# Penalty threshold search: seven tiles regrouped from four groups into two that span ScalarE and VectorE

## The chip, the cores and the metric

The kernel runs as one program on all 8 cores of one Trainium2 chip. A core has TensorE (matmuls), VectorE (DVE), ScalarE (ACT), GpSimd (POOL) and SyncE (SP, which issues the DMAs); each runs its own queue in order, and they meet through semaphores. The metric is the device time in microseconds of the slowest core. The kernel before took 1019.78 us (median of three runs, 1017.39 to 1019.87).

## The reference

Two transformer-like layers on an input of 2 x 1024 x 128. The part of concern stands in the first attention. It builds a penalty FF from the first head's scores, and each query row keeps only the 203 past keys of lowest penalty (and itself):

```python
S_shifted = jnp.roll(S, 1, axis=-2).at[:, 0, :].set(0.0)
FF = jnp.cumsum(S_shifted, axis=-2)
att = att - FF[:, None]
memory_budget = max(1, int(T * ratio))              # 204 of 1024
FF_mod = jnp.where(causal[None], FF, jnp.inf)
sorted_idx = jnp.argsort(FF_mod, axis=-1)
eff_k = jnp.minimum(memory_budget - 1, i + 1)
sel = i[None, :] < eff_k[:, None]
keep = keep.at[..., sorted_idx].set(sel) | jnp.eye(T)
att = jnp.where(keep[:, None], att, neg_inf)
y = jax.nn.softmax(att, axis=-1) @ v
```

The mixture of 16 small experts that is added to this attention (`y = silu(x w_gate) * (x w_up) @ w_down`, weighted by a top-8 gate) does not depend on the penalties, and the kernel computes it at the same time as the search.

## The kernel before, in words

The program is a row of stages, each a block in which every engine has a queue of its own; at a block's end all engines of the core meet. The order is: norm, penalty, experts (with the search), attention, project, delta, and twice a window layer with an MLP. The change is in the experts stage (`experts_stage`, L434) and its helper class `Selection` (L261).

**The search.** `pen` holds the penalties as float32, 8 tiles of 128 query rows; tile t has 128 x (t + 1) key columns. Tile 0 needs no search; tiles 1 to 7 do. For every row the kernel finds the threshold by bisection over the bit pattern of a non-negative float: a candidate `cand` (int32, read as float32 under the name `candf`) starts with bit 30 set, and for each of 31 bits the kernel counts how many of the row's penalties lie below it, compares with the wanted number, and clears or keeps the bit and sets the next. One bit must be finished before the same tile's next bit is counted.

**A count** is one pass over a tile. On ScalarE (`act_count`, L288) it is an activation with the function Sign and bias `candf`, with an accumulator output into one column of `count`; on VectorE (`dve_count`, L314) it is a tensor_scalar with is_lt and an accumulator output. The trace shows an accumulator output as an instruction of its own behind the count (ACTIVATION_READ_ACCUMULATOR, DVE_READ_ACCUMULATOR). The trace calls the junk output of a count `yT`.

**An update** (`dve_update`, L319) runs on VectorE on a few columns, one for each tile: L329 compares `count` with `want` into `few`, L334 makes the bit mask `biti` out of it, L338 xors it into `cand`. Each of the three needs the result of the one ahead of it, and waits for it by a semaphore.

**The groups.** ScalarE counts tile 7 as the group ACT_1 and tiles 6, 5, 2 as the group ACT_2; VectorE counts tile 4 as DVE_1 and tiles 3, 1 as DVE_2. `dve_bit` (L341) writes VectorE's order for one bit: count DVE_1; update ACT_1 of this bit and DVE_2 of the bit before, as a pair whose steps are interleaved (L329, L329, L334, L334, L338, L338); count DVE_2; update DVE_1 and ACT_2, again as an interleaved pair. ScalarE's order for one bit (L524 to L528) is tile 7, then 6, 5, 2, with a silu of the experts ahead of them in some bits.

**The experts** go through in 18 steps n, placed at bits 2, 3, 5, 6, 8, ... 29 by `step_at` (L452). A step is: three matmul groups (L552 to L555), a silu on ScalarE (L522), two multiplications on VectorE (L470, L471, "elementwise", placed between the first update of the bit and the count of DVE_2), one more matmul group (L560).

**The end.** After bit 30, `dve_finish` (L350) updates DVE_2 once more, counts each of the tiles that ScalarE had counted once more on VectorE (L359, with is_le), and corrects their thresholds by three short operations (L364, L365, L367). Then the block ends and the attention stage begins (on VectorE at L419, on TensorE at L645).

Of the kernel before, what the change touches and what calls it, by code (L numbers as in the profile page):

```python
# [10 lines left out]
ALU = mybir.AluOpType  # L11
ACT = mybir.ActivationFunctionType
# [4 lines left out]
P = 128  # L17
# [238 lines left out]
def joff(t):  # L256

    return P * t * (t + 1) // 2


class Selection:  # L261
# [3 lines left out]


    BITS = 31
    ACT_1, ACT_2, DVE_1, DVE_2 = GROUPS = [[7], [6, 5, 2], [4], [3, 1]]
    ON_ACT = GROUPS[:2]
    COLUMN = {t: i for i, t in enumerate(sum(GROUPS, []))}  # L270
    FIRST_STEPS = 2

    def __init__(self, nc, m, step, cand_ready, act_counted):
        self.nc, self.m, self.step = nc, m, step
        self.cand_ready = dict(zip(map(tuple, self.GROUPS), cand_ready))
        self.act_counted = dict(zip(map(tuple, self.ON_ACT), act_counted))
        self.steps = 0

    def columns(self, group):
        return slice(self.COLUMN[group[0]], self.COLUMN[group[-1]] + 1)  # L280

    def act_count(self, act, group, bit):
        nc, m = self.nc, self.m
        act.wait_ge(self.cand_ready[tuple(group)], bit + 1)
        for t in group:
            i = self.COLUMN[t]

            nc.scalar.activation(m.junk[:, joff(t):joff(t) + P * (t + 1)], m.pen[:, t, 0:P * (t + 1)], ACT.Sign,  # L288
                                 bias=m.candf[:, i:i + 1], scale=-1.0,
                                 accum_out=m.count[:, i:i + 1]).then_inc(self.act_counted[tuple(group)], 1)  # L290

    def act_bit(self, act, bit):
        for group in self.ON_ACT:
            self.act_count(act, group, bit)

    def add(self, ins):
        ins.then_inc(self.step, 1)
# [3 lines left out]
    def dve_start(self, dve):  # L301
        nc, m = self.nc, self.m
        n = self.add(nc.vector.memset(m.few[:], float(2 ** (self.BITS - 1))))
        dve.wait_ge(self.step, n)
        for group in self.GROUPS:
            c = self.columns(group)
            nc.vector.tensor_copy(m.cand[:, c], m.few[:, c]).then_inc(self.cand_ready[tuple(group)], 1)

    def dve_count(self, dve, group, bit):
        nc, m = self.nc, self.m  # L310
        dve.wait_ge(self.cand_ready[tuple(group)], bit + 1)
        for t in group:
            i = self.COLUMN[t]
            n = self.add(nc.vector.tensor_scalar(m.junk[:, joff(t):joff(t) + P * (t + 1)], m.pen[:, t, 0:P * (t + 1)],  # L314
                                                 m.candf[:, i:i + 1], 0.0, ALU.is_lt, ALU.add,
                                                 accum_out=m.count[:, i:i + 1]))
        return n

    def dve_update(self, dve, groups):  # L319

        nc, m = self.nc, self.m
        done = []
        for group, bit, counted in groups:
            c = self.columns(group)
            if counted is None:
                dve.wait_ge(self.act_counted[tuple(group)], len(group) * (bit + 1))
            else:
                dve.wait_ge(self.step, counted)
            done.append(self.add(nc.vector.tensor_tensor(m.few[:, c], m.count[:, c], m.want[:, 0, c], ALU.is_ge)))  # L329
        for k, (group, bit, _) in enumerate(groups):  # L330
            c = self.columns(group)
            value, following = float(2 ** (self.BITS - 1 - bit)), float(2 ** (self.BITS - 2 - bit)) if bit < self.BITS - 1 else 0.0
            dve.wait_ge(self.step, done[k])
            done[k] = self.add(nc.vector.tensor_scalar(m.biti[:, c], m.few[:, c], value, following, ALU.mult, ALU.add))  # L334
        for k, (group, bit, _) in enumerate(groups):
            c = self.columns(group)
            dve.wait_ge(self.step, done[k])
            nc.vector.tensor_tensor(m.cand[:, c], m.cand[:, c], m.biti[:, c],  # L338
                                    ALU.bitwise_xor).then_inc(self.cand_ready[tuple(group)], 1)

    def dve_bit(self, dve, bit, between=None):  # L341

        n = self.dve_count(dve, self.DVE_1, bit)
        self.dve_update(dve, [(self.ACT_1, bit, None)] + ([(self.DVE_2, bit - 1, self.last)] if bit else []))
        if between:
            between()
        self.last = self.dve_count(dve, self.DVE_2, bit)
        self.dve_update(dve, [(self.DVE_1, bit, n), (self.ACT_2, bit, None)])

    def dve_finish(self, dve):  # L350
        nc, m = self.nc, self.m
        self.dve_update(dve, [(self.DVE_2, self.BITS - 1, self.last)])


        for group in self.ON_ACT:
            dve.wait_ge(self.cand_ready[tuple(group)], self.BITS + 1)
            for t in group:
                i = self.COLUMN[t]
                n = self.add(nc.vector.tensor_scalar(m.junk[:, joff(t):joff(t) + P * (t + 1)], m.pen[:, t, 0:P * (t + 1)],  # L359
                                                     m.candf[:, i:i + 1], 0.0, ALU.is_le, ALU.add,  # L360
                                                     accum_out=m.count[:, i:i + 1]))
        c = slice(0, sum(map(len, self.ON_ACT)))
        dve.wait_ge(self.step, n)
        dve.wait_ge(self.step, self.add(nc.vector.tensor_tensor(m.few[:, c], m.count[:, c], m.want[:, 1, c], ALU.is_lt)))  # L364
        dve.wait_ge(self.step, self.add(nc.vector.tensor_tensor(m.few[:, c], m.few[:, c], m.candf[:, c], ALU.mult)))  # L365

        self.add(nc.vector.scalar_tensor_tensor(out=m.candf[:, c], in0=m.few[:, c], scalar=1.5 * 2.0 ** -24,  # L367
                                                in1=m.candf[:, c], op0=ALU.mult, op1=ALU.add))


class Dropping:
# [62 lines left out]
def experts_stage(nc, m, packs):  # L434
# [5 lines left out]

    with signals(nc, "pack0 pack1 sq_ready root_ready dv logits_ready scores_ready topk_step combT_turned "
                     "combT_ready gates_ready silu_ready hidden_ready used_pack out_done out_ready "
                     "select_step cand_act1 cand_act2 cand_dve1 cand_dve2 act_counted1 act_counted2") as (
            pack0, pack1, sq_ready, root_ready, dv, logits_ready, scores_ready, topk_step, combT_turned,
            combT_ready, gates_ready, silu_ready, hidden_ready, used_pack, out_done, out_ready,
            select_step, cand_act1, cand_act2, cand_dve1, cand_dve2, act_counted1, act_counted2):
        pack_sem = [pack0, pack1]
        nloop = PACKS // 2
        sel = Selection(nc, m, select_step, [cand_act1, cand_act2, cand_dve1, cand_dve2], [act_counted1, act_counted2])
# [1795 lines left out]
def shape_constants():  # L2245

    i = np.arange(P)
    r, c = i[:, None], i[None, :]
    f = lambda z: np.ascontiguousarray(z, dtype=np.float32)
    tiles = np.array(sorted(Selection.COLUMN, key=Selection.COLUMN.get))  # L2250
# [105 lines left out]
```

## Time and profile before

| what | value |
|---|---|
| median of 3 runs | 1019.78 us (1017.39 to 1019.87) |
| profiled execution: span of the slowest core (core 3), the only time the profile gives for it | 1016.8 us |
| spans of the eight cores in it | 1007.4 to 1016.8 us |
| TensorE busy | 854.2 us (84%) |
| VectorE busy | 639.6 us (63%) |
| ScalarE busy | 472.2 us (46%) |
| GpSimd busy | 140.0 us (14%) |

The span runs from the first to the last instruction of a core. The median of the runs is 2.98 us above the profiled span. Busy shares are means over stages with different limits. In the profile's slices of 25.4 us each, those from 76 to 178 us show ScalarE at 9 tenths or more and VectorE too, while TensorE has 6 to 9 tenths; this is the search. TensorE's granted clock is 0.7 to 0.8 of full speed there.

### The profile page before, as it was taken

The numbers are of one execution on the slowest core, as the hardware profiler recorded it, in microseconds if no ns is written. First come the engines' busy times: TensorE is split into PE (matmuls) and PEld (weight loads), VectorE is DVE, ScalarE is ACT, GpSimd is POOL, SyncE is SP. The second block draws the span as 40 slices with busy tenths as digits, with TensorE's granted clock in tenths as the row PEclk, the third lists the DMA queues.
The fourth block names the chain that finished last, engine by engine and source line by source line (L and its number), as shares of the span: only waits on it lengthen the run. The fifth ranks groups of instructions, "written<-read, shape, count | busy, mean of one in ns | idle before, by whom it ended". The sixth has DMA issues, their size and how long they took to land. (4 is left out here: it accounts for less than half of the span.)

```text
span 1016.8 us, 15007 instructions; the slowest of 8 cores (1007.4 to 1016.8 us)
## 1 busy us (share of the span) xinstructions
PE 854.2 (84%) x5059; PEld 582.6 (57%) x5059; DVE 639.6 (63%) x1972; ACT 472.2 (46%) x1095; POOL 140.0 (14%) x116
## 2 busy tenths in 40 slices
PE   4859787667999999999999755999999966876895
PEld 2423222244666666666666443988888953763684
DVE  4459999889555555555555177688788724645452
ACT  1069999743555565555655053122211014533452
POOL 1300000254000000000000004122233003302320
PEclk9977878678999999999999975899999956878787
DMA  5000000000000000000000001000000000002000
GB/s 118 9 22 21 22 21 11 1 8 2 8 2 8 2 8 9 2 9 1 9 1 2 0 1 67 1 1 1 2 1 1 1 0 26 1 1 92 0 1 6
DMA packets 10859, 12.70 MB, mean 12 GB/s; under 512 B 3136, under 2 KB 8128, under 8 KB 10784
## 3 DMA queue, kind: packets, MB, share of 16 engines
q1 hardware_dynamic: 10784, 11.75, 4.0%
q8 instruction: 41, 0.67, 0.3%
q14 instruction: 34, 0.28, 0.1%
HBM read 11.61 MB, written 0.13 MB: 12 GB/s over the span
## 5 line engine op out<-in xcount | busy, mean ns | idle before, releaser
L663 PE MATMUL ps<-kT,qT 128*128 128x512 f32 (+3 forms) x384 | 150.8, 506 | 10.0 <-DVE nmax L763 8.0
L763 DVE CUSTOM_DVE_ANT_0 prob<-ps,pen 128x256 f32<-128x256 f32 (+7 forms) x128 | 96.5, 757 | 79.5 <-PE ps L663 76.8
L850 ACT ACTIVATE prob<-prob,nmax 128x256 f32<-128x256 f32 (+7 forms) x128 | 98.7, 771 | 40.6 <-DVE nmax L763 38.3
L288 ACT ACTIVATE yT<-pen,cand 128x1024 bf16<-128x1024 f32 (+1 forms) x124 | 114.1, 924 | 0.6
L683 PE MATMUL ps<-ident,prob 128*128 128x128 f32 x576 | 89.6, 283 | 5.0 <-ACT pT L862 2.7
L663 PEld LDWEIGHTS ps<-kT,qT 128*128 128x128 f32 x384 | 64.8, 198 | 46.1 <-issue 31.3
L700 PEld LDWEIGHTS ps<-pT,v 128*64 128x64 f32 x1152 | 63.3, 138 | 45.0 <-issue 43.8
L683 PEld LDWEIGHTS ps<-ident,prob 128*128 128x128 f32 x576 | 66.2, 143 | 34.5 <-issue 26.9
L700 PE MATMUL ps<-pT,v 128*64 128x128 f32 x1152 | 78.4, 281 | 7.7 <-DVE pT L775 4.5
L862 ACT ACTIVATE pT<-ps 128x512 f32<-128x512 f32 (+2 forms) x96 | 52.3, 544 | 35.0 <-PE ps L683 34.1
L775 DVE COPY pT<-ps 128x128 f32<-128x128 f32 (+3 forms) x96 | 46.8, 488 | 34.0 <-PE ps L683 34.0
L314 DVE TENSOR_SCALAR_CACHE_REDUCE yT<-pen,cand 128x640 bf16<-128x640 f32 (+2 forms) x93 | 62.5, 697 | 0.4
L867 ACT ACTIVATE rsums<-ps 128x128 f32<-128x128 f32 x64 | 17.8, 278 | 76.0 <-PE ps L705 76.0
L560 PE MATMUL ps<-hid,pack 128*128 128x512 f32 x36 | 28.9, 898 | 25.8 <-DVE hid L471 25.8
L950 POOL MEMSET wk<- 128x1 f32 x1 | 0.1, 98 | 340.4 <-SPq L947 340.4
L1875 DVE CUSTOM_DVE_ANT_0 yT<-ps,band 128x192 f32<-128x192 f32 x48 | 17.1, 356 | 44.0 <-PE ps L1685 43.9
L1372 ACT ACTIVATE pT<-ps,dec 128x128 f32<-128x128 f32 x64 | 18.3, 368 | 54.0 <-PE ps L1244 54.0
L1387 ACT ACTIVATE vw<-ps 128x128 f32<-128x128 f32 x16 | 4.4, 278 | 78.4 <-PE ps L1289 78.4
L787 DVE TENSOR_TENSOR yT<-ps,rsums 128x128 f32<-128x128 f32 x64 | 18.3, 286 | 34.5 <-ACT rsums L867 34.3
L1266 PE MATMUL ps<-silu,prob 128*128 128x128 f32 x256 | 35.1, 288 | 4.8 <-DVE silu L1420 4.6
L645 PE MATMUL ps<-xnT,wst 128*128 128x512 f32 x64 | 31.9, 625 | 7.0 <-PEq L65 7.0
L1266 PEld LDWEIGHTS ps<-silu,prob 128*128 128x128 f32 x256 | 31.6, 196 | 8.5 <-DVE silu L1420 7.2
(374 smaller groups left out, 1756.4 us busy)
## 6 DMA issues: line engine op xcount, KB each, us to landing
pack<-in_packs SPq DMA_DIRECT2D x9, 256.0 KB, 2.6
wst<-in_qkv_packs SPq DMA_DIRECT2D x8, 192.0 KB, 2.3
wqkv<-in_wqkv SPq DMA_DIRECT2D x2, 768.0 KB, 5.1
srelu<-in_rope SPq DMA_DIRECT2D x2, 512.0 KB, 3.4
w<-in_w SPq DMA_DIRECT2D x2, 341.0 KB, 2.9
xp<-in_x SPq DMA_DIRECT2D x1, 512.0 KB, 4.0
wprojT<-in_wprojT SPq DMA_DIRECT2D x1, 512.0 KB, 3.8
wo<-in_wo SPq DMA_DIRECT2D x2, 256.0 KB, 6.7
```

Of the source, the lines that this page charges most:

```text
L288: nc.scalar.activation(m.junk[:, joff(t):joff(t) + P * (t + 1)], m.pen[:, t, 0:P * (t + 1)], ACT.Sign, bias=m.candf[:, i:i + 1], scale=-1. ...
L314: n = self.add(nc.vector.tensor_scalar(m.junk[:, joff(t):joff(t) + P * (t + 1)], m.pen[:, t, 0:P * (t + 1)], m.candf[:, i:i + 1], 0.0, ALU ...
L560: ins = nc.tensor.matmul(m.ps[:, 6 + half, :], m.pack[:, s, 2 * P:3 * P], m.hid[:, half, :], start=False, stop=False, skip_group_check=True)
L645: nc.tensor.matmul(m.ps[:, 2 * j + half, :], m.wst[:, j * P:(j + 1) * P], m.xnT[:, half * HALF:(half + 1) * HALF], start=True, stop=True). ...
L663: ins = nc.tensor.matmul(m.ps[:, SB[h] + a // HALF, 0:b - a], m.qT[:, h, t * P:(t + 1) * P], m.kT[:, a:b], start=True, stop=True)
L683: ins = nc.tensor.transpose(m.ps[:, GB[g % 2], (k - k0) * P:(k - k0 + 1) * P], m.prob[:, u % 4, k * P:(k + 1) * P], m.ident[:])
L700: nc.tensor.matmul(m.ps[r, bank, 0:P], m.v[:, k, r], m.pT[:, h, k, :], start=(k == 0), stop=(k == t))
L763: nc.vector.tensor_tensor_reduce(m.prob[:, u % 4, 0:w], m.psf[:, SB[h] * HALF:SB[h] * HALF + w], m.pen[:, t, 0:w], 1.0, 3.0e38, ALU.add, A ...
L775: nc.vector.tensor_copy(m.pT[:, u % 2, k0:k1, :].rearrange("p k q -> p (k q)"), m.ps[:, GB[1], 0:(k1 - k0) * P]).then_inc(evac_d, 1)
L850: nc.scalar.activation(m.prob[:, u % 4, 0:w], m.prob[:, u % 4, 0:w], ACT.Exp, bias=m.nmax[:, u % 4:u % 4 + 1], scale=-1.0, accum_out=m.esu ...
L862: nc.scalar.activation(m.pT[:, u % 2, k0:k1, :].rearrange("p k q -> p (k q)"), m.ps[:, GB[0], 0:(k1 - k0) * P], ACT.Copy).then_inc(evac_a, 1)
L1266: ins = nc.tensor.matmul(bank(k + g)[:, h, :], lhs[:, g * G + h, :], rhs[:, g * G + h, :], start=True, stop=True)
```

## The change

The tiles now lie in two groups: group 0 ("a") is tile 7 on ScalarE with tiles 4 and 1 on VectorE, group 1 ("b") is tiles 6 and 5 on ScalarE with tiles 3 and 2 on VectorE. So tile 2 (384 columns) is counted by VectorE. The columns of `count`, `cand` and `want` are put in the order 7, 4, 1, 3, 2, 6, 5, so that each group is one slice (3 and 4 columns), and an update of a group is one chain of three operations over that slice. The update waits for VectorE's own counts and for ScalarE's. There is one `cand_ready` semaphore per group (two instead of four). At the end only tiles 7, 6 and 5 are counted once more, and their thresholds are corrected in two slices.

```diff
-    ACT_1, ACT_2, DVE_1, DVE_2 = GROUPS = [[7], [6, 5, 2], [4], [3, 1]]
+    ON_ACT = [[7], [6, 5]]
+    ON_DVE = [[4, 1], [3, 2]]
+    ORDER = [7, 4, 1, 3, 2, 6, 5]
+    HALVES = [slice(0, 3), slice(3, 7)]
...
+    def dve_update(self, dve, half, bit, counted):
+
+        nc, m, c = self.nc, self.m, self.HALVES[half]
...
+        dve.wait_ge(self.step, counted)
+        dve.wait_ge(self.act_counted[half], len(self.ON_ACT[half]) * (bit + 1))
+        dve.wait_ge(self.step, self.add(nc.vector.tensor_tensor(m.few[:, c], m.count[:, c], m.want[:, 0, c], ALU.is_ge)))
+        dve.wait_ge(self.step, self.add(nc.vector.tensor_scalar(m.biti[:, c], m.few[:, c], value, following, ALU.mult,
+                                                                ALU.add)))
+        nc.vector.tensor_tensor(m.cand[:, c], m.cand[:, c], m.biti[:, c], ALU.bitwise_xor).then_inc(self.cand_ready[half], 1)
 
     def dve_bit(self, dve, bit, between=None):
 
-        n = self.dve_count(dve, self.DVE_1, bit)
-        self.dve_update(dve, [(self.ACT_1, bit, None)] + ([(self.DVE_2, bit - 1, self.last)] if bit else []))
+        n = self.dve_count(dve, 0, bit)
+        if bit:
+            self.dve_update(dve, 1, bit - 1, self.last)
         if between:
             between()
-        self.last = self.dve_count(dve, self.DVE_2, bit)
-        self.dve_update(dve, [(self.DVE_1, bit, n), (self.ACT_2, bit, None)])
+        self.last = self.dve_count(dve, 1, bit)
+        self.dve_update(dve, 0, bit, n)
 
     def dve_finish(self, dve):
         nc, m = self.nc, self.m
-        self.dve_update(dve, [(self.DVE_2, self.BITS - 1, self.last)])
+        self.dve_update(dve, 1, self.BITS - 1, self.last)
...
-        c = slice(0, sum(map(len, self.ON_ACT)))
         dve.wait_ge(self.step, n)
...
+        for c in (slice(0, 1), slice(5, 7)):
+            few, cand = m.few[:, c], m.candf[:, c]
+            dve.wait_ge(self.step, self.add(nc.vector.tensor_tensor(few, m.count[:, c], m.want[:, 1, c], ALU.is_lt)))
+            dve.wait_ge(self.step, self.add(nc.vector.tensor_tensor(few, few, cand, ALU.mult)))
+
+            self.add(nc.vector.scalar_tensor_tensor(out=cand, in0=few, scalar=1.5 * 2.0 ** -24, in1=cand,
+                                                    op0=ALU.mult, op1=ALU.add))
```

VectorE's queue before, from the count of tile 4 in bit 1 on (the names in brackets are the semaphores that a row waits for; `select_step` is VectorE's own):

```order
L314 TENSOR_SCALAR yT,count<-pen,cand 128x640 [waits cand_dve1]
L329 TENSOR_TENSOR few<-count,want 128x1 [waits act_counted1]
L329 TENSOR_TENSOR few<-count,want 128x2 [waits select_step]
L334 TENSOR_SCALAR biti<-few 128x1 [waits select_step]
L334 TENSOR_SCALAR biti<-few 128x2 [waits select_step]
L338 TENSOR_TENSOR cand<-cand,biti 128x1 [waits select_step]
L338 TENSOR_TENSOR cand<-cand,biti 128x2 [waits select_step]
L314 TENSOR_SCALAR yT,count<-pen,cand 128x512 [waits cand_dve2]
L314 TENSOR_SCALAR yT,count<-pen,cand 128x256
L329 TENSOR_TENSOR few<-count,want 128x1 [waits select_step]
L329 TENSOR_TENSOR few<-count,want 128x3 [waits act_counted2]
```

And in the changed kernel, the whole of bit 1, from the count of tile 4 to the update of group a:

```order
L310 TENSOR_SCALAR yT,count<-pen,cand 128x640 [waits cand_a]
L310 TENSOR_SCALAR yT,count<-pen,cand 128x256
L321 TENSOR_TENSOR few<-count,want 128x4 [waits act_counted_b,select_step]
L322 TENSOR_SCALAR biti<-few 128x4 [waits select_step]
L324 TENSOR_TENSOR cand<-cand,biti 128x4 [waits select_step]
L310 TENSOR_SCALAR yT,count<-pen,cand 128x512 [waits cand_b]
L310 TENSOR_SCALAR yT,count<-pen,cand 128x384
L321 TENSOR_TENSOR few<-count,want 128x3 [waits act_counted_a,select_step]
L322 TENSOR_SCALAR biti<-few 128x3 [waits select_step]
L324 TENSOR_TENSOR cand<-cand,biti 128x3 [waits select_step]
```

Two chains of three remain of what was two interleaved pairs (twelve short rows per bit before, six now), tile 1 has moved ahead of the first update, and a count of 384 columns has come in behind that of 512. The chain behind the first two counts is now that of group b, and what it feeds is the count right behind it.

ScalarE's queue before, bit 1 and the silu that stands ahead of bit 2:

```order
L288 ACTIVATE yT,count<-pen,cand 128x1024 [waits cand_act1]
L288 ACTIVATE yT,count<-pen,cand 128x896 [waits cand_act2]
L288 ACTIVATE yT,count<-pen,cand 128x768
L288 ACTIVATE yT,count<-pen,cand 128x384
L522 ACT_TABLE_LOAD
L522 ACTIVATE silu<-ps 128x512 [waits gates_ready]
```

And in the changed kernel:

```order
L287 ACTIVATE yT,count<-pen,cand 128x1024 [waits cand_a]
L287 ACTIVATE yT,count<-pen,cand 128x896 [waits cand_b]
L287 ACTIVATE yT,count<-pen,cand 128x768
L509 ACT_TABLE_LOAD
L509 ACTIVATE silu<-ps 128x512 [waits gates_ready]
```

The 384-column count has left this queue; the waits for candidates stand where they stood, ahead of tile 7 and of tile 6.

## Rows read from the trace of the kernel before

**Rows 1.** Spans of two other cores (us from first to last instruction, mean granted clock).

```profile
core 1: 1007.4 us, clock 0.886
...
core 7: 1013.8 us, clock 0.887
```

**Rows 2.** Groups by shape, 60 to 195 us: busy us, mean ns | idle us before, releaser.

```profile
L288 ACT ACTIVATE yT<-pen,cand 128x896 bf16<-128x896 f32 x31 | 32.1, 1034 | 0.6
...
L329 DVE TENSOR_TENSOR few<-count,want 128x1 f32<-128x1 f32 x62 | 9.6, 155 | 7.4 <-ACT yT L288 7.4
```

**Rows 3.** Timeline of ScalarE in one bit: start us, duration us, engine, line, operation.

```profile
129.80 1.14 ACT L288 ACTIVATE yT<-pen,cand 128x1024 bf16<-128x1024 f32 x1
...
132.88 0.61 ACT L288 ACTIVATE yT<-pen,cand 128x384 bf16<-128x384 f32 x1
...
133.48 1.14 ACT L288 ACTIVATE yT<-pen,cand 128x1024 bf16<-128x1024 f32 x1
```

**Rows 4.** Timeline of VectorE in and after one bit without elementwise work.

```profile
126.49 0.25 DVE L338 TENSOR_TENSOR cand<-cand,biti 128x1 int32<-128x1 int32 x2
126.68 0.88 DVE L314 TENSOR_SCALAR_CACHE_REDUCE yT<-pen,cand 128x640 bf16<-128x640 f32 x1
...
127.49 0.23 DVE L329 TENSOR_TENSOR few<-count,want 128x1 f32<-128x1 f32 x2
...
128.15 0.75 DVE L314 TENSOR_SCALAR_CACHE_REDUCE yT<-pen,cand 128x512 bf16<-128x512 f32 x1
...
128.82 0.48 DVE L314 TENSOR_SCALAR_CACHE_REDUCE yT<-pen,cand 128x256 bf16<-128x256 f32 x1
...
129.22 0.40 DVE L329 TENSOR_TENSOR few<-count,want 128x1 f32<-128x1 f32 x2
...
131.62 0.68 DVE L470 TENSOR_TENSOR hid<-ps,silu 128x512 f32<-128x512 f32 x1
...
132.94 0.73 DVE L314 TENSOR_SCALAR_CACHE_REDUCE yT<-pen,cand 128x512 bf16<-128x512 f32 x1
```

**Rows 5.** Timeline of VectorE and ScalarE in bits 0 to 2.

```profile
65.15 0.16 DVE L329 TENSOR_TENSOR few<-count,want 128x1 f32<-128x1 f32 x1 [2.47 <-ACT yT L288]
...
65.53 0.16 DVE L338 TENSOR_TENSOR cand<-cand,biti 128x1 int32<-128x1 int32 x1
65.61 0.74 DVE L314 TENSOR_SCALAR_CACHE_REDUCE yT<-pen,cand 128x512 bf16<-128x512 f32 x1
...
66.05 0.92 ACT L288 ACTIVATE yT<-pen,cand 128x768 bf16<-128x768 f32 x1
...
71.35 1.28 ACT L522 ACT_TABLE_LOAD   x1
...
72.64 0.60 ACT L522 ACTIVATE silu<-ps 128x512 f32<-128x512 f32 x1
...
76.27 0.74 DVE L314 TENSOR_SCALAR_CACHE_REDUCE yT<-pen,cand 128x512 bf16<-128x512 f32 x1
```

**Rows 6.** Timeline of VectorE at the end of the stage.

```profile
191.44 1.27 DVE L359 TENSOR_SCALAR_CACHE_REDUCE yT<-pen,cand 128x1024 bf16<-128x1024 f32 x1
...
193.70 1.01 DVE L359 TENSOR_SCALAR_CACHE_REDUCE yT<-pen,cand 128x768 bf16<-128x768 f32 x1
...
194.64 0.61 DVE L359 TENSOR_SCALAR_CACHE_REDUCE yT<-pen,cand 128x384 bf16<-128x384 f32 x1
195.17 0.08 DVE L359 DVE_READ_ACCUMULATOR yT<-pen,cand 128x1 f32 x1
195.29 0.17 DVE L364 TENSOR_TENSOR few<-count,want 128x4 f32<-128x4 f32 x1
...
195.68 0.16 DVE L367 SCALAR_TENSOR_TENSOR cand<-few,cand 128x4 f32<-128x4 f32 x1
```

**Rows 7.** Line L364 on core 1: duration ns min/median/max, first and last start us.

```profile
L364 DVE TENSOR_TENSOR few<-count,want x1: 165/165/165, 191.2 to 191.2; 128x4 f32<-128x4 f32 x1
```

**Rows 8.** Line L364 on core 7, the same columns.

```profile
L364 DVE TENSOR_TENSOR few<-count,want x1: 166/166/166, 190.8 to 190.8; 128x4 f32<-128x4 f32 x1
```

More of the change, by code:

```diff
@@ L267 @@
     BITS = 31
-    ACT_1, ACT_2, DVE_1, DVE_2 = GROUPS = [[7], [6, 5, 2], [4], [3, 1]]
-    ON_ACT = GROUPS[:2]
-    COLUMN = {t: i for i, t in enumerate(sum(GROUPS, []))}
+    ON_ACT = [[7], [6, 5]]
+    ON_DVE = [[4, 1], [3, 2]]
+    ORDER = [7, 4, 1, 3, 2, 6, 5]
+    COLUMN = {t: i for i, t in enumerate(ORDER)}
+    HALVES = [slice(0, 3), slice(3, 7)]
     FIRST_STEPS = 2
@@ L274, in __init__, with act_bit @@
         self.nc, self.m, self.step = nc, m, step
-        self.cand_ready = dict(zip(map(tuple, self.GROUPS), cand_ready))
-        self.act_counted = dict(zip(map(tuple, self.ON_ACT), act_counted))
+        self.cand_ready, self.act_counted = cand_ready, act_counted
         self.steps = 0
-    def columns(self, group):
-        return slice(self.COLUMN[group[0]], self.COLUMN[group[-1]] + 1)
-    def act_count(self, act, group, bit):
+    def act_bit(self, act, bit):
         nc, m = self.nc, self.m
[L284 to L294, printed above, removed]
+        for half in range(2):
+            act.wait_ge(self.cand_ready[half], bit + 1)
+            for t in self.ON_ACT[half]:
+                i = self.COLUMN[t]
+                ins = nc.scalar.activation(m.junk[:, joff(t):joff(t) + P * (t + 1)], m.pen[:, t, 0:P * (t + 1)], ACT.Sign,
+                                           bias=m.candf[:, i:i + 1], scale=-1.0,
+                                           accum_out=m.count[:, i:i + 1])
+                ins.then_inc(self.act_counted[half], 1)
     def add(self, ins):
@@ L304, in dve_start, with dve_count @@
         dve.wait_ge(self.step, n)
[L305 to L309, printed above, removed]
+        for half in range(2):
+            c = self.HALVES[half]
+            nc.vector.tensor_copy(m.cand[:, c], m.few[:, c]).then_inc(self.cand_ready[half], 1)
+    def dve_count(self, dve, half, bit):
         nc, m = self.nc, self.m
-        dve.wait_ge(self.cand_ready[tuple(group)], bit + 1)
-        for t in group:
+        dve.wait_ge(self.cand_ready[half], bit + 1)
+        for t in self.ON_DVE[half]:
             i = self.COLUMN[t]
@@ L317, in dve_count @@
         return n
[L319 to L339, printed above, removed]
+    def dve_update(self, dve, half, bit, counted):
+        nc, m, c = self.nc, self.m, self.HALVES[half]
+        value, following = float(2 ** (self.BITS - 1 - bit)), float(2 ** (self.BITS - 2 - bit)) if bit < self.BITS - 1 else 0.0
+        dve.wait_ge(self.step, counted)
[4 more added lines that the diff above has]
+        nc.vector.tensor_tensor(m.cand[:, c], m.cand[:, c], m.biti[:, c], ALU.bitwise_xor).then_inc(self.cand_ready[half], 1)
@@ L350, in dve_finish @@
+        self.dve_update(dve, 0, bit, n)
     def dve_finish(self, dve):
         nc, m = self.nc, self.m
-        self.dve_update(dve, [(self.DVE_2, self.BITS - 1, self.last)])
-        for group in self.ON_ACT:
-            dve.wait_ge(self.cand_ready[tuple(group)], self.BITS + 1)
-            for t in group:
+        self.dve_update(dve, 1, self.BITS - 1, self.last)
+        for half in range(2):
+            dve.wait_ge(self.cand_ready[half], self.BITS + 1)
+            for t in self.ON_ACT[half]:
@@ L361, in dve_finish @@
                                                      accum_out=m.count[:, i:i + 1]))
-        c = slice(0, sum(map(len, self.ON_ACT)))
         dve.wait_ge(self.step, n)
[L364 to L368, printed above, removed]
+        for c in (slice(0, 1), slice(5, 7)):
[4 more added lines that the diff above has]
+                                                    op0=ALU.mult, op1=ALU.add))
 class Dropping:
@@ L442, in experts_stage @@
                      "combT_ready gates_ready silu_ready hidden_ready used_pack out_done out_ready "
-                     "select_step cand_act1 cand_act2 cand_dve1 cand_dve2 act_counted1 act_counted2") as (
+                     "select_step cand_a cand_b act_counted_a act_counted_b") as (
             pack0, pack1, sq_ready, root_ready, dv, logits_ready, scores_ready, topk_step, combT_turned,
             combT_ready, gates_ready, silu_ready, hidden_ready, used_pack, out_done, out_ready,
-            select_step, cand_act1, cand_act2, cand_dve1, cand_dve2, act_counted1, act_counted2):
+            select_step, cand_a, cand_b, act_counted_a, act_counted_b):
         pack_sem = [pack0, pack1]
         nloop = PACKS // 2
-        sel = Selection(nc, m, select_step, [cand_act1, cand_act2, cand_dve1, cand_dve2], [act_counted1, act_counted2])
+        sel = Selection(nc, m, select_step, [cand_a, cand_b], [act_counted_a, act_counted_b])
         steps = 2 * PACKS
@@ L2249, in shape_constants @@
     f = lambda z: np.ascontiguousarray(z, dtype=np.float32)
-    tiles = np.array(sorted(Selection.COLUMN, key=Selection.COLUMN.get))
+    tiles = np.array(Selection.ORDER)
     row = tiles[None, :] * P + r
```

## The prediction, made before the changed kernel ran

> **What bounds the kernel now.** I began with the page's header and slices: the search's stretch shows VectorE and ScalarE near full and TensorE below. The groups by shape then tell which of the two is late. ScalarE has hardly a gap: its 31 counts of 896 columns were preceded by 0.6 us of idle time in all [rows 2]. The timeline of ScalarE shows one bit without a silu: 129.80 to 133.48, so 3.68 us, of which the 384-column count is 0.60 (132.88 to 133.48) [rows 3]. VectorE is barely behind. It was idle 7.4 us in total ahead of its one-column updates, always for ScalarE's counts [rows 2], 2.47 us of it at the start where ScalarE comes late [rows 5]. Its own work in a bit, from the timeline of VectorE [rows 4]: count of tile 4, 126.68 to 127.49, 0.81; first pair of chains, 127.49 to 128.15, 0.66; counts of tiles 3 and 1, 128.15 to 129.22, 1.07; second pair, three steps of 0.19, 0.57. Sum 3.11 us. An elementwise step adds 131.62 to 132.94, 1.32, on VectorE, and 0.48 for the silu on ScalarE (0.60 long, the next count starting about 0.12 before its end) [rows 4, 5]. So bits without experts' work are bound by ScalarE (3.68 against 3.11), bits with it by VectorE (4.3 against 4.16), and they roughly even out, as ScalarE can run half a bit ahead. The question is therefore whether the new queue of the later engine is longer than this mixture of both. TensorE doesn't set the stage's end: it waits for the products of the elementwise step.
>
> **What goes from ScalarE.** 31 counts of 0.60: its bit falls to 3.08 us, 3.56 with a silu. From then on it is the fast engine. Its counts of tiles 6 and 5 are needed 1.21 us into the next bit (behind tiles 4 and 1), and, started when the candidates of group b come (0.81 + 0.40 + 0.57 = 1.78 into the bit), they end 1.95 + 0.1 later, 3.8 into a bit of 3.55; the update stands at 4.76. So about 0.9 us of slack. Tile 7 is needed only at the bit's end. I count ScalarE's waits from bit 2 on as nothing; the cover is VectorE's own longer queue.
>
> **What comes to VectorE.** A count of 384 columns lasts 194.64 to 195.17, 0.53 us, start to start [rows 6]. The counts of a bit become 0.81 + 1.07 + 0.53 = 2.41.
>
> **The updates.** Twelve short operations per bit become six, but they are not what an update's time is made of. In the interleaved pair both chains run side by side: a row "x2" of two operations lasts 0.23 to 0.25, and the next dependent step starts 0.19 after the one before (126.49 to 126.68) [rows 4]. A chain alone is in the trace too: at 65.15 the first step of a single chain starts, at 65.53 the third, so 0.19 per step again [rows 5]. The second chain of a pair was thus almost free, and taking it out brings back almost nothing: two updates cost 6 x 0.19 = 1.14 against 0.66 + 0.57 = 1.23 now. The 0.09 comes from the count of tile 3, which today depends on the pair's second chain. Three or four columns instead of one change nothing: three-step sums are led by the fixed part of an operation, and the correction on four columns steps by 0.19 or 0.20 as well (195.29 to 195.68 for two steps) [rows 6].
>
> The Trainium skill speaks here, in "VectorE: DVE Perf Modes", section "The DRAIN you can't avoid" and its rules for authors: the next operation starts only when the pipe is empty, a semaphore costs nothing extra, so reduce the number of operations rather than the waits. By that rule six operations fewer of about 0.155 us would be worth 0.93 per bit. The spacings above speak against it for these tiny dependent operations: two independent ones share a step. By the rows the sum is as I give it below; by the rule see the rival.
>
> **The update's second wait.** It now waits for VectorE's own counter and ScalarE's. Both are signalled before the instruction's turn: the counts it needs ended a whole count group earlier. Behind it stand the other two steps, and then the next count and ScalarE's. The trace has no such update with two waits. Lower bound nothing; upper, one more slot of the shortest spacing between two operations, 65.53 to 65.61, 0.08 [rows 5], on 61 updates: 4.9 us. I take nothing, since the waits are met during the 0.4 to 0.5 us of the count ahead.
>
> **One bit after:** 2.41 + 1.14 = 3.55 us, 0.44 more than VectorE's own 3.11. With an elementwise step: it starts 0.08 behind the chain's third operation, on which it does not depend, and takes 1.32, where a dependent count would have started after 0.19: 1.32 + 0.08 - 0.19 = 1.21 more.
>
> **The start.** ScalarE begins tile 7 where it did. The first update starts at 65.15 as before [rows 5], now behind all four counts, which are done by 64.1. It ends at 65.72, tiles 4 and 1 take 1.21 to 66.93. The update of group b needs tile 5, 66.05 + 0.92 + 0.12 (the distance at tile 7 between its end and the update) = 67.09. Then 0.57 + 1.20 (tiles 3 and 2: 0.67 + 0.53) + 0.57 bring bit 2 at 69.43. Its counts and update of group b end at about 71.1. The silu's table load, 71.35 today, comes two 384-column counts earlier, 70.15; the silu of 0.60 ends at 70.15 + 1.29 + 0.60 = 72.04. So the first elementwise step starts at about 72.1 and the count of tile 3 behind it at 73.4, where today it is 76.27: 2.9 us ahead [rows 5].
>
> **The sum.** From 73.4: rest of bit 2, 1.20 + 0.57 = 1.77; bits 3 to 30, 28 x 3.55 = 99.4; 17 elementwise steps x 1.21 = 20.6; last update of group b and the start behind it, 0.19 + 0.19 + 0.08 = 0.46. That is 195.6 for the first recount, 191.44 today [rows 6]: 4.2 us later. So the head start of 2.9 is given back with 7.1 on top. The tail: today 191.44 to 195.68, 4.24. After: 2.26 + 0.94 for the three recounts, 0.12, and two corrections of three steps one behind the other, 0.19 x 4 + 0.08: 4.16, a gain of 0.1. The stage ends 4.1 us later. Everything behind it (attention on all engines) starts at the stage's end and is not touched, so the shift reaches the end of the kernel: the profiled span of 1016.8 becomes 1020.9. The median of the runs lies 2.98 above that span, 1019.78 + 4.1 = 1023.9 us, 0.40% slower. What a measurement of this kernel can tell from no change is about 0.3%, 3.1 us.
>
> **The rivals.**
> A. *The later stages give it back.* The shift meets TensorE's clock at another phase. The rest behind L364 differs between cores that run the same code: 1007.4 - 191.2 = 816.2 on core 1, 1013.8 - 190.8 = 823.0 on core 7 [rows 1, 7, 8]. If the slowest core falls towards the faster of these, up to 6.8 us less: 1023.9 - 6.8 = 1017.1, not slower. It decides from 4.1 us of gain in the stages behind. For it: the 6.8 themselves, on clocks that differ by 0.001. Against it: the metric is the maximum of eight cores and the median of several runs, which averages such luck out. The mechanism by half, 1020.5, would read as no change.
> B. *The number of operations counts*, the skill's rule as this kernel would show it: each short operation takes its whole 0.155 us [rows 2] and nothing overlaps. An update of three would take 0.47 instead of 0.57; 57 updates in the sum above give 5.7 us less, 1018.2. Against it: the single chain's 0.38 us for two steps.
> C. *The second wait costs a slot*, 4.9 us at most: 1028.8. For it: no row shows such an update. Against it: it is met early.
> D. *ScalarE stays late.* Were the slack of 0.9 us not there, each bit would wait for tiles 6 and 5, say 0.1 to 0.2 us on 28 bits, 3 to 6 us: 1027 to 1030. Against it: the queue lengths, 3.56 against 4.76 in bits with a silu.
>
> **How the numbers follow.** Forecast (stage 3 to 5.5 us longer and nothing given back) 0.62; A 0.22, of it 0.06 to below 1016.7; B 0.03; C 0.08; D 0.05. Faster by over 0.3% needs 1016.7 or less: 0.06. Within 0.3% (to 1022.8): the rest of A, B, and the low edge of the forecast where the runs' own spread of 2.5 us takes a third of the gap, 0.16 + 0.03 + 0.07 = 0.26. Slower: 0.68. The range of 8 in 10 goes from 1020.5 (half of A) to 1028 (most of C).
>
> **What would show it.** In the changed profile: a bit without elementwise work lasts 3.5 to 3.6 us on VectorE with no idle time; the spacing of the chain's steps is 0.19; ScalarE has gaps of about 0.5 us per bit ahead of tiles 7 or 6, about 0.9 on average with the elementwise bits (4.25 against 3.36 us); the first elementwise step starts near 72 us; the recounts begin about 4.2 us later than today on the same core's clock (134 us of stage become 138). I am wrong if the update's steps are closer than 0.17 (B) or a gap stands ahead of the update's first operation (C, D), or if the stage is 4 us longer and the end is not (A).

## The result, and the profile after

The changed kernel took 1027.83 us (median of four runs, 1026.7 to 1028.12), the kernel before beside it 1018.61 us (1017.39 to 1019.87). The ratio is 1.0084, with a 95% interval of 1.0069 to 1.0098: the change makes the kernel slower by 9.2 us. Forecast were 4.1 us more, 1023.9 us, and a range of 1020.5 to 1028. A second comparison on another chip gave 1028.3 against 1020.07 us, a ratio of 1.0077 (1.0057 to 1.0097). In some executions of every version TensorE's granted clock is lower on half of the cores and the time longer; such executions are left out of the ratios, and where a chip had many of them the stage lengths are compared and not the times.

The page of the changed kernel, its slowest core:

```profile
span 1026.1 us, 14882 instructions; the slowest of 8 cores (1013.0 to 1026.1 us)
...
PE 856.1 (83%) x5059; PEld 583.5 (57%) x5059; DVE 647.7 (63%) x1847; ACT 456.9 (45%) x1033; POOL 140.1 (14%) x116
...
L287 ACT ACTIVATE yT<-pen,cand 128x1024 bf16<-128x1024 f32 (+2 forms) x93 | 96.2, 1035 | 22.9 <-DVE cand L324 22.9
```

VectorE's busy time rose from 639.6 to 647.7 us, ScalarE's fell from 472.2 to 456.9. ScalarE's counts, which were preceded by almost no idle time [rows 2], now wait 22.9 us in this line for VectorE's candidates. By shape, between 55 and 205 us (busy us, mean ns | idle us before, releaser):

```profile
L287 ACT ACTIVATE yT<-pen,cand 128x1024 bf16<-128x1024 f32 x31 | 35.4, 1143 | 13.1 <-DVE cand L324 13.1
L287 ACT ACTIVATE yT<-pen,cand 128x896 bf16<-128x896 f32 x31 | 32.3, 1041 | 9.8 <-DVE cand L324 9.8
...
L321 DVE TENSOR_TENSOR few<-count,want 128x4 f32<-128x4 f32 x31 | 4.9, 159 | 0.4 <-ACT yT L287 0.4
L321 DVE TENSOR_TENSOR few<-count,want 128x3 f32<-128x3 f32 x31 | 4.8, 156 | 1.1 <-ACT yT L287 1.1
```

The waits have changed sides: before, VectorE's updates waited for ScalarE; now they wait 1.5 us in all, and ScalarE waits at both of its groups, tile 7 (13.1) and tile 6 (9.8).

The timeline of VectorE in one bit without elementwise work, from the count of tile 4 to the next (start us, duration us):

```profile
127.29 0.88 DVE L310 TENSOR_SCALAR_CACHE_REDUCE yT<-pen,cand 128x640 bf16<-128x640 f32 x1
...
128.09 0.47 DVE L310 TENSOR_SCALAR_CACHE_REDUCE yT<-pen,cand 128x256 bf16<-128x256 f32 x1
...
128.50 0.16 DVE L321 TENSOR_TENSOR few<-count,want 128x4 f32<-128x4 f32 x1
128.69 0.17 DVE L322 TENSOR_SCALAR biti<-few 128x4 int32<-128x4 f32 x1
128.89 0.16 DVE L324 TENSOR_TENSOR cand<-cand,biti 128x4 int32<-128x4 int32 x1
129.09 0.75 DVE L310 TENSOR_SCALAR_CACHE_REDUCE yT<-pen,cand 128x512 bf16<-128x512 f32 x1
...
129.76 0.61 DVE L310 TENSOR_SCALAR_CACHE_REDUCE yT<-pen,cand 128x384 bf16<-128x384 f32 x1
...
130.30 0.16 DVE L321 TENSOR_TENSOR few<-count,want 128x3 f32<-128x3 f32 x1
130.49 0.17 DVE L322 TENSOR_SCALAR biti<-few 128x3 int32<-128x3 f32 x1
130.69 0.16 DVE L324 TENSOR_TENSOR cand<-cand,biti 128x3 int32<-128x3 int32 x1
130.89 0.88 DVE L310 TENSOR_SCALAR_CACHE_REDUCE yT<-pen,cand 128x640 bf16<-128x640 f32 x1
```

The bit lasts 127.29 to 130.89, 3.60 us, where [rows 4] gave 3.11 for VectorE's own work. Nothing waits. The counts take 0.80, 0.41, 0.67 and 0.54, together 2.42 where 2.41 was forecast (129.09 to 130.30 for 512 and 384 columns). A chain takes 128.50 to 129.09, 0.59, and 130.30 to 130.89, 0.59.

The length of the stage as a whole is taken from the start of the memset ahead of the search to the end of the last threshold correction. On the slowest core of before (core 3) and of after (core 5):

```profile
61.37 0.06 DVE L303 MEMSET few<- 128x7 f32 x1
```

```profile
60.73 0.06 DVE L299 MEMSET few<- 128x7 f32 x1
...
200.61 0.16 DVE L354 SCALAR_TENSOR_TENSOR cand<-few,cand 128x2 f32<-128x2 f32 x1
```

That is 134.5 us before (with the last row of [rows 6]) and 140.0 after. Over the cores it is 133.7 to 134.7 before, the median 133.8, and 140.0 to 140.2 after, in both of its profiles. So 6.2 us of the 9.2 lie in the stage; the rest lies behind it and is taken up below.

### The profile page after: what moved, and what is told of

It is laid out like the page before. It is cut to its first block and busy times, and to the rows that moved or that the text cites. A ratio compares the mean times of both kernels' runs of the same rounds, so it can differ in the third digit from the quotient of the medians.

```text
span 1026.1 us, 14882 instructions; the slowest of 8 cores (1013.0 to 1026.1 us)
## 1 busy us (share of the span) xinstructions
PE 856.1 (83%) x5059; PEld 583.5 (57%) x5059; DVE 647.7 (63%) x1847; ACT 456.9 (45%) x1033; POOL 140.1 (14%) x116
## 5 line engine op out<-in xcount | busy, mean ns | idle before, releaser
L287 ACT ACTIVATE yT<-pen,cand 128x1024 bf16<-128x1024 f32 (+2 forms) x93 | 96.2, 1035 | 22.9 <-DVE cand L324 22.9
L310 DVE TENSOR_SCALAR_CACHE_REDUCE yT<-pen,cand 128x640 bf16<-128x640 f32 (+1 forms) x124 | 79.0, 675 | 1.5
```

Source lines behind the costliest of these rows:

```text
L287: ins = nc.scalar.activation(m.junk[:, joff(t):joff(t) + P * (t + 1)], m.pen[:, t, 0:P * (t + 1)], ACT.Sign, bias=m.candf[:, i:i + 1], sca ...
```

## The experiments

Stage lengths are read on each core as above; VectorE and ScalarE set them. Where no time is given for a version, only its stage length is compared.

**Only the move of the tile.** The kernel before with one line changed:

```diff
-    ACT_1, ACT_2, DVE_1, DVE_2 = GROUPS = [[7], [6, 5, 2], [4], [3, 1]]
+    ACT_1, ACT_2, DVE_1, DVE_2 = GROUPS = [[7], [6, 5], [4], [3, 2, 1]]
```

> Half of the change alone: the four groups and the interleaved pairs of the kernel before, but the 384-column tile is counted on VectorE with tiles 3 and 1. Theory (VectorE's queue sets the stage, and the moved count is the whole loss): VectorE's bit becomes 3.11 + 0.53 = 3.64 us, where the changed kernel has 3.60, so the stage (from the memset ahead of the search to the last threshold correction) takes about 141 us against 139.9 changed and 133.7 before, and the kernel 1027 to 1030 us. Rival (the two single chains are what costs): the stage stays within 2 us of before, 134 to 136 us, and the kernel at 1019 to 1022 us.

The first and last row of the stage on core 0:

```profile
60.33 0.06 DVE L303 MEMSET few<- 128x7 f32 x1
...
202.68 0.16 DVE L367 SCALAR_TENSOR_TENSOR cand<-few,cand 128x3 f32<-128x3 f32 x1
```

142.5 us, on all cores 142.5 or 142.6: 8.7 us longer than before, and 2.5 longer than the changed kernel. The move alone is more than the whole loss; the theory's 141 was 1.5 too low. Its bit is the 3.64 that was forecast (core 5, a bit without elementwise work):

```profile
129.84 0.88 DVE L314 TENSOR_SCALAR_CACHE_REDUCE yT<-pen,cand 128x640 bf16<-128x640 f32 x1
...
133.48 0.88 DVE L314 TENSOR_SCALAR_CACHE_REDUCE yT<-pen,cand 128x640 bf16<-128x640 f32 x1
```

VectorE has the same counts here as in the changed kernel and sets the pace in both, so 3.64 against 3.60 is what the form of the updates is worth: two single chains instead of two interleaved pairs bring 0.04 us per bit. Most of the 2.5 us between the two stages lies at the start: bit 3 begins 15.9 us behind the memset here and 13.8 in the changed kernel, where the first update, which waits for ScalarE's first count, stands behind all four of VectorE's counts and not behind the first.

**Only the regrouping.** The changed kernel with the tile back on ScalarE:

```diff
-    ON_ACT = [[7], [6, 5]]
-    ON_DVE = [[4, 1], [3, 2]]
-    ORDER = [7, 4, 1, 3, 2, 6, 5]
+    ON_ACT = [[7], [6, 5, 2]]
+    ON_DVE = [[4, 1], [3]]
+    ORDER = [7, 4, 1, 3, 6, 5, 2]
```

> The other half alone: two groups with one chain each, as in the changed kernel, but the 384-column tile stays on ScalarE behind tiles 6 and 5. Theory (VectorE's queue sets the stage): VectorE's bit is 1.88 of counts + 1.2 of updates = 3.08 us, ScalarE's 3.68, which is the mixture of before; stage 133 to 135 us, kernel 1017 to 1021 us. Rival (the single chains cost): stage 138 us or more, kernel 1023 or more.

> The two groups with the 384-column tile on ScalarE once more, for a time on an undisturbed chip. Theory (the stage's length is all that differs): stage 132.0 us again, time 1.5 to 2.5 us below before. Rival: the time is that of before within 0.1%, the stage's 2 us being given back behind it.

```profile
60.50 0.06 DVE L299 MEMSET few<- 128x7 f32 x1
...
192.39 0.16 DVE L354 SCALAR_TENSOR_TENSOR cand<-few,cand 128x3 f32<-128x3 f32 x1
```

These rows of core 0 give 132.0 us, and all cores of both runs lie at 132.0 to 132.3, 1.8 below before. The two single chains don't cost anything; they bring a little. The time did not tell: the ratio of the second run was 0.9983 (0.9917 to 1.0048), so the rival that it is given back is neither shown nor excluded. From 132.0 to 140.0 the same move of the tile costs 8.0 us in this grouping, 8.7 in the other.

**Fewer counts of the moved tile.** In `dve_count` the tile is skipped in bits 9 to 30:

```diff
-        for t in self.ON_DVE[half]:
+        for t in [t for t in self.ON_DVE[half] if t != 2 or bit < 9]:
```

> The changed kernel with VectorE's count of the 384-column tile left out in bits 9 to 30 (22 of 31 bits; part of the computation is missing, and that tile's thresholds are wrong). Theory: the stage is VectorE's queue from end to end, so it shortens by the whole 22 x 0.53 = 11.7 us to about 128 us, and the kernel comes to 1016 us. Rival (ScalarE's groups come too late for the updates): VectorE would only wait longer for tiles 6 and 5, and less than 6 us come back: 1022 us or more.

The stage took 128.8 to 128.9 us on all cores, 11.2 less than the changed kernel, against 11.7 for 22 counts. The changed kernel's stage is VectorE's queue, and ScalarE is not near to taking over: with VectorE's bit 0.53 shorter its counts still wait, 5.3 us at tile 7 and 7.5 at tile 6 (by shape, 60 to 192 us):

```profile
L287 ACT ACTIVATE yT<-pen,cand 128x1024 bf16<-128x1024 f32 x31 | 35.4, 1141 | 5.3 <-DVE cand L324 5.3
L287 ACT ACTIVATE yT<-pen,cand 128x896 bf16<-128x896 f32 x31 | 32.1, 1037 | 7.5 <-DVE cand L324 7.0
...
L321 DVE TENSOR_TENSOR few<-count,want 128x4 f32<-128x4 f32 x31 | 4.9, 159 | 1.0 <-ACT yT L287 0.9
```

The 0.5 us that did not come back is the last row: the last update of group b, which has no counts of tiles 4 and 1 ahead of it, waits 0.93 us for ScalarE where it waited 0.39 in the changed kernel.

**Updates of one column.**

```diff
         nc, m, c = self.nc, self.m, self.HALVES[half]
+        if bit:
+            c = slice(c.start, c.start + 1)
```

> The changed kernel, each update after the first bit done on one column of its group instead of three or four (part of the computation is missing: most thresholds stay where the first bit put them). Theory (the width of the short operations is what made a chain 0.60 us instead of the 0.57 forecast): steps fall back to 0.19 us, 60 chains get 0.03 shorter, the stage takes 138 us and the kernel 1.5 to 2 us less than the changed one. Rival (a single chain costs 0.60 at any width, the difference lies in the waits): nothing changes, stage 139.9 us.

138.8 us on all cores, 1.2 less than the changed kernel: 60 chains of 0.02. The middle step, the mask, does most of it: it lasts 170 ns on 4 columns and 154 on one. By shape, the changed kernel (L322) and this one, where the same operation is L324 (60 to 192 us):

```profile
L322 DVE TENSOR_SCALAR biti<-few 128x4 int32<-128x4 f32 x29 | 4.9, 170 | 1.0
```

```profile
L324 DVE TENSOR_SCALAR biti<-few 128x1 int32<-128x1 f32 x58 | 8.9, 154 | 2.0
```

**The kernel before, made longer.** No part of the change, only repeated counts:

```diff
         n = self.dve_count(dve, self.DVE_1, bit)
+        if bit == 15:
+            for _ in range(7):
+                dve.wait_ge(self.step, n)
+                n = self.dve_count(dve, self.DVE_1, bit)
```

> The kernel before with nothing of the change, but VectorE repeats its 640-column count of tile 4 seven times at bit 15 of the search, each waiting for the one ahead, about 0.88 us each. The changed kernel's stage is 5.5 to 6.4 us longer than before, but its time rose by 9.2 us. Theory 1 (a later start of the stages behind is passed on as it is, and the rest of the 9.2 is spread between executions and cores): stage 139 to 140.5 us on all cores, time 5 to 7 us above before. Theory 2 (a later end of this stage costs the stages behind another 2 to 3 us): time 8 to 10 us above before, and the part behind the stage longer by 2 us or more on cores of equal clock.

> The changed kernel once more. Its first comparison gave 9.2 us (1027.83 against 1018.61), its stage is only 6.3 us longer. Theory 1 (the 3 us between are the spread of executions, in which another core ends last each time): stage 140.0 us, time 5.5 to 7.5 us above the undisturbed runs of before. Theory 2 (the later stages lose 3 us with it every time): 8.5 to 10 us above.

> The kernel before with its stage lengthened by 6 us of repeated counts, once more, beside the changed kernel on one chip. Theory 1 (only the stage's length matters): 4.5 to 7 us above before and within 1.5 us of the changed kernel. Theory 2 (something of the changed kernel itself costs behind the stage): the changed kernel is 2 us or more above this one.

In its first run the stage was 139.7 or 139.8 us on seven cores and the time unclear (ratio 1.0012, 0.9929 to 1.0096). In its second, beside the changed kernel: 1025.98 us (five of six runs between 1025.54 and 1026.35), 5.9 above before with 1020.07, for 6.0 us of stage on the median core (139.7 to 139.9 on five cores, 140.6 on three). Theory 1 held for it. The changed kernel, with a stage of 140.1 to 140.2 us, took 1028.3 (four of its six runs between 1028.28 and 1028.57, one 1024.74), 2.3 us more than this one. So the stages behind pass a shift on as it is, and the changed kernel has another 2 to 3 us, in most executions though not all.

In the profiles they lie in the last two layers. TensorE's granted clock (PEclk, the number behind the five engines' busy times) in the 38 us from 662 us behind the stage's end on, and in 20 us from 720 on, for two cores of the changed kernel whose stage ended at the same moment, 200.8 and 200.9:

```profile
862.80:900.80 38.00, 34.26 (x174) 27.73 (x174) 20.79 (x65) 19.02 (x54) 11.20 (x10) 0.77 0.00 1
920.80:940.80 20.00, 13.02 (x40) 7.52 (x41) 6.19 (x19) 7.34 (x12) 1.35 (x3) 0.67 0.31 105
```

```profile
862.80:900.80 38.00, 34.18 (x188) 28.34 (x188) 21.83 (x71) 20.10 (x58) 11.21 (x10) 0.83 0.00 1
920.80:940.80 20.00, 14.77 (x41) 8.01 (x42) 7.22 (x16) 7.21 (x11) 2.93 (x5) 0.68 0.35 116
```

and for the lengthened kernel before, core 3, whose stage ended at 201.0:

```profile
863.00:901.00 38.00, 34.16 (x188) 28.38 (x187) 21.68 (x70) 20.10 (x58) 11.20 (x10) 0.83 0.00 0
```

Up to 661 us behind the stage the three agree within 0.4 us. Then core 5 had 0.77 where the others had 0.83, and 174 matmuls are recorded where they have 188. It needed 825.3 us behind the stage, core 0 822.3, and the lengthened kernel's core 3 822.6. Of the kernel before, no core needed more than 822.4 in its profile, and the cores of [rows 7, 8] are the two ends of its spread, 815.6 and 822.4. The changed kernel had 825.3 on the slowest core of both its profiles.

**The changed kernel, made longer**, with four repeated counts in the same place:

> The changed kernel with its stage lengthened: at bit 15 VectorE repeats the count of tile 4 four times, each waiting for the one ahead, 0.88 us each, 3.5 us in all. The slowest cores of the changed kernel needed 825.3 us behind the stage, 2.7 more than any core of the kernel before, at a lower granted clock in the last two layers. Theory 1 (it is where in its pattern the clock stands when the last layers come, and another 3.5 us changes that): stage 143.5 us, no core, or only other cores, with 825 us behind the stage, time 0 to 2.5 us above the changed kernel's 1028.3. Theory 2 (the changed kernel loses it at any position): 825.3 us again on the cores that start late, time 3 to 4 us above, 1031 to 1032.

The stage took 143.8 us and the kernel 1031.96, 3.7 above 1028.3, with 825.0 and 825.1 us behind the stage on the two cores that ended last, and again this (core 3):

```profile
866.00:904.00 38.00, 34.25 (x174) 27.92 (x174) 20.79 (x65) 19.02 (x54) 11.20 (x10) 0.77 0.00 1
```

Theory 1 falls as it was put: a shift of 3.7 us did not end it. What puts TensorE's clock on this course 660 us later is open. The stage's length alone does not explain it, as the lengthened kernel before has it on none of the eight cores of its profile. In the three profiles of the changed kernel and its lengthened form it came only on cores that began the search at 59.8 us or later, and so on the slowest, and not on all of them. The woven kernel below, with a stage 12.6 us shorter, shows the same course on other cores: in each of its two profiles two cores that began between 56.9 and 58.9 needed 825.1 to 825.5 us behind the stage, again at 0.77. They had begun early, and of the woven kernel's 6.4 us of stage 6.1 reached the end all the same. So the course is not the changed kernel's alone, and what is its own may be only that late cores are the ones that take it.

**The woven order.** If a step costs its wait, another operation can stand in it. The same groups, counts and six short operations as the changed kernel, in another order:

```diff
+    def woven(self, counts, steps, early):
+        if early and steps:
+            steps.pop(0)()
+        for count in counts:
+            count()
+            if steps:
+                steps.pop(0)()
+        for step in steps:
+            step()
...
+        self.woven(self.count_steps(dve, 0, bit), self.update_steps(dve, 1, bit - 1) if bit else [], busy_before)
         if between:
             between()
+        self.woven(self.count_steps(dve, 1, bit), self.update_steps(dve, 0, bit), busy)
```

`count_steps` gives one count per tile, `update_steps` the operations compare, mask and flip with their waits; `busy` says that the bit has elementwise work.

> The changed kernel with the same groups, the same counts and the same six short operations per bit, only in another order on VectorE: the steps of an update stand between the counts of the other group (compare, count, mask, count, flip) instead of one behind the other; the compare stands ahead of the first count where the bit before (group b) or this bit (group a) has elementwise work. Theory (a chain's step costs 0.20 us because it waits for the step ahead, and only 0.08 of it is the engine's): four or five of six steps per bit fall to about 0.08, so the stage shortens by about 12 us, to 127 to 130 us, 4 to 6 us below the kernel before. Rival (a short operation costs what it lasts, 0.16 us, wherever it stands): at most 0.04 a step comes back, stage 137 us or more.

> The woven order once more: stage 127.4 us again, so 6.4 us shorter than before, and the kernel 5.5 to 8 us below before and 12 to 14 below the changed one. If less than 4 us reach the end, the later stages give part of it back.

The stage took 127.4 us on all cores in both runs, 12.6 below the changed kernel and 6.4 below before. In time: 1013.94 us against 1020.07, so this version is faster than both kernels, ratio 0.9939 (0.9921 to 0.9956); in its first run the ratio was 0.9851 (0.9778 to 0.9923), against times of before that scattered from 1020 to 1035 us. The first and last row of the stage, and one bit without elementwise work, core 2:

```profile
61.38 0.06 DVE L299 MEMSET few<- 128x7 f32 x1
...
188.60 0.16 DVE L371 SCALAR_TENSOR_TENSOR cand<-few,cand 128x2 f32<-128x2 f32 x1
```

```profile
129.82 0.16 DVE L324 TENSOR_TENSOR few<-count,want 128x4 f32<-128x4 f32 x1
129.90 0.87 DVE L311 TENSOR_SCALAR_CACHE_REDUCE yT<-pen,cand 128x640 bf16<-128x640 f32 x1
...
130.70 0.17 DVE L328 TENSOR_SCALAR biti<-few 128x4 int32<-128x4 f32 x1
130.77 0.47 DVE L311 TENSOR_SCALAR_CACHE_REDUCE yT<-pen,cand 128x256 bf16<-128x256 f32 x1
...
131.17 0.16 DVE L332 TENSOR_TENSOR cand<-cand,biti 128x4 int32<-128x4 int32 x1
131.36 0.75 DVE L311 TENSOR_SCALAR_CACHE_REDUCE yT<-pen,cand 128x512 bf16<-128x512 f32 x1
...
132.03 0.16 DVE L324 TENSOR_TENSOR few<-count,want 128x3 f32<-128x3 f32 x1
132.11 0.61 DVE L311 TENSOR_SCALAR_CACHE_REDUCE yT<-pen,cand 128x384 bf16<-128x384 f32 x1
...
132.64 0.16 DVE L328 TENSOR_SCALAR biti<-few 128x3 int32<-128x3 f32 x1
132.84 0.16 DVE L332 TENSOR_TENSOR cand<-cand,biti 128x3 int32<-128x3 int32 x1
133.03 0.88 DVE L311 TENSOR_SCALAR_CACHE_REDUCE yT<-pen,cand 128x640 bf16<-128x640 f32 x1
```

From count to count 3.13 us, where it was 3.60 in the changed kernel; this bit's compare for group b stands just ahead of it, at 129.82, as the bit before had elementwise work, and takes another 0.08. The mask at 130.70 takes 0.07 until the next count starts, the compare at 132.03 takes 0.08. The flips, with nothing put behind them, still take 0.19, and so does the mask at 132.64 (0.20), as only two counts were there to put between three steps.

**The woven order with other groups**, tiles 7 | 2 and 6, 5 | 4, 3, 1 (ScalarE | VectorE), the compare always first:

> The woven order with tiles 7 and 2 in group a (7 on ScalarE, 2 on VectorE) and tiles 6, 5 and 4, 3, 1 in group b, and the compare always ahead of the first count. Theory: with the updates hidden, group b's candidates come earlier in the bit, ScalarE's 3.36 us per bit becomes the nearest limit, stage 125 to 128 us, 6 to 9 us below before. Rival (the compare ahead of the counts waits for ScalarE): VectorE stands idle ahead of the compare, stage 129 us or more.

129.2 us, 1.8 longer than the other woven kernel: the rival's number, though not its cause, for VectorE waited for ScalarE only once, 2.93 us at the start. In the course of the bits, core 2:

```profile
126.20 0.47 DVE L311 TENSOR_SCALAR_CACHE_REDUCE yT<-pen,cand 128x256 bf16<-128x256 f32 x1
...
126.74 0.17 DVE L324 TENSOR_TENSOR few<-count,want 128x5 f32<-128x5 f32 x1
...
127.35 0.17 DVE L328 TENSOR_SCALAR biti<-few 128x5 int32<-128x5 f32 x1
127.55 0.17 DVE L332 TENSOR_TENSOR cand<-cand,biti 128x5 int32<-128x5 int32 x1
```

The compare stands directly behind the last count that it needs and starts 0.54 after that count's start, where a count of 256 columns is followed after 0.40 by anything else; and group a's single count leaves no place between mask and flip. That these two are the whole 1.8 us is read from the rows and was not tested by itself.

## Why the prediction was right or wrong

**The direction and the cause were right.** Moving the tile from the engine that had 3.68 us per bit to the one that had 3.11, but also the elementwise work, made the second the later one in nearly every bit: shown by the two halves (8.7 and 8.0 us for the move, a gain of 1.8 for the regrouping alone) and by the 11.2 us that came back for 22 counts.

**The size was half.** 4.1 us were forecast, 9.2 and 8.2 measured. In absolute terms it looks better, 1023.9 against 1027.83, because the kernel before took 1018.61 us in the comparison and not the 1019.78 that the sum started from. Of the gap, 0.7 us is the baseline, 1.4 the stage, and 2 to 3 lie behind it. The steps that failed:

*The baseline.* I summed against core 3, the slowest, whose stage was 134.5 us. Six of the eight cores had 133.7 to 133.9. The changed stage has one length on all. The sum put it at 134.5 + 4.1 = 138.6; that is 4.8 above the median core, not 4.1.

*"Three or four columns instead of one change nothing."* They do: a chain took 0.59 to 0.60 instead of 0.57, so the bit 3.60 instead of 3.55, 1.4 us in 28 bits. The run with one column gave 1.2 back. The row with four columns that I relied on [rows 6] is of other operations, and its two steps took 0.39 together, 0.195 each, which the sum rounded to 0.19.

*"I count ScalarE's waits from bit 2 on as nothing."* True of the bits up to 30, but not of the end. The final update of group b has no counts of tiles 4 and 1 ahead of it, which were the cover:

```profile
195.41 0.16 DVE L324 TENSOR_TENSOR cand<-cand,biti 128x3 int32<-128x3 int32 x1
195.97 0.17 DVE L321 TENSOR_TENSOR few<-count,want 128x4 f32<-128x4 f32 x1 [0.39 <-ACT yT L287]
```

It waited 0.39 us. The elementwise step added 4.79 - 3.60 = 1.19 instead of 1.21, which takes 0.3 off. Together 1.4 + 0.4 - 0.3 = 1.5 us up to the first recount: forecast 134.2 behind the memset, measured 196.45 - 60.73 = 135.7.

*"The shift reaches the end of the kernel."* The shift did, 5.9 of 6.0 us in the run that had only the shift. The changed kernel had 2 to 3 us on top, at a lower granted clock in the last two layers. Rival A named the place and had the sign wrong for it: it looked only at what the slowest core might gain. I had no term for a loss there, and the upper bound of 1028 us held 1027.83 by other costs that did not come (C and D); that the time fell inside the range was luck. What causes the loss is open.

**What held:** the start of the search (first elementwise step forecast 10.7 us behind the memset, measured 71.43 - 60.73 = 10.7); the counts' 2.41 us; the tail (4.16 us from the first recount to the last operation, 196.45 to 200.61); the second wait, which costs nothing (the compare at 130.30 starts together with the read of the accumulator before it, 0.54 behind the count's start), so that rival C did not come. ScalarE's idle time ahead of its counts came as the forecast had it, though smaller: 22.9 us, 0.74 for each of 31 bits, where about 0.9 was expected.

**B, and the Trainium skill's rule.** "VectorE: DVE Perf Modes", section "The DRAIN you can't avoid", has it that the next operation starts only when the pipe is empty and that a semaphore costs nothing extra, and its rules for authors say to reduce operations and not semaphores; the section adds that a next operation that nothing holds starts earlier. By the rows, six operations fewer per bit brought 0.04 us where VectorE sets the pace (3.64 to 3.60), and not the 0.93 of the prediction's reading of the rule, while the same number of operations in another order brought 12.6 us of stage, 0.4 per bit. For chains of tiny operations the trace does not agree with the rule for authors: a dependent operation, with its wait, starts 0.19 to 0.21 us after the one it needs, an independent one after 0.07 or 0.08. Whether the difference is the semaphore or the emptying of the pipe ahead of a dependent operation, no run here separates.

## What to carry to other kernels

Count what each engine has to do in a period, with its shared work included, before moving anything between engines: where two engines take turns at being the later one, the side that receives an operation soon has no slack left. The 31 moved counts of 0.53, 16.4 us of work, cost 8.0 to 8.7 us, as VectorE had waited for part of the time; from there on each count was paid nearly in full (11.2 of 11.7 us for 22). A step in a chain of small dependent operations cost 0.19 to 0.21 us here, of which 0.07 to 0.08 was left with independent work behind it, so put such work between the steps; merging two chains that already ran side by side brought 0.04 us per bit. And compare stage lengths on each core as well as the kernel's time: they showed differences of 1 us where the times of one kernel scattered by 15.

## What the runs showed that I had not expected

The length of this stage is the same within 0.1 us on all cores of a profile of the changed kernel, while the kernel before had two lengths, 133.7 to 133.9 and 134.5 to 134.7, and kept them when it was lengthened. And TensorE's granted clock was lower, 0.77 for 0.83, for 38 us in layers that start 660 us behind the stage: in the changed kernel on cores that end last, for 2 to 3 us of its time, in the woven one on cores that had begun early. What decides which core takes that course was not found.
